# Layer 0's conditioning and the preparation in one block, with another order of copies and transposes

### What does this kernel compute?

```python
W = weight[subject_id]          # one of 8 matrices (256 x 256) for each batch row
b = bias[subject_id]
y = jnp.einsum('bnh,boh->bno', x, W) + b[:, None, :]
...
global_context = x.mean(axis=1, keepdims=True)   # x is the y above: sums over the 64 tokens
```

### Which lines change?

The two blocks of `prepare` and the block of `layer0_cond` become one block. The work of `prepare` on each engine is placed within that engine's order of work in the joined block: on TensorE behind the products of chunk 0, on VectorE behind its three matrix copies of chunk 0, on GpSimd at the start, on ScalarE the small loads at the start and the loads of the network's weights behind its copies of chunk 0. Its PSUM comes from the buffer of the transposes, and its tables lie behind the work buffers. TensorE transposes chunk c - 1 between the two halves of the products of chunk c. VectorE copies its three matrices of the next chunk ahead of, between and behind the additions and sums, and ScalarE copies its two between its copies of results. No arithmetic is changed.

```diff
-    with nc.psum_tensor("prep_psum", [P, 5, 512], F32) as ps:
-        with nc.Block() as block:
...
-        n_loads = 11
-        with nc.Block() as block:
...
+        ps_prep = [ps_turn[:, i // KD, i % KD] for i in range(4)]
+
+        @block.sync
+        def _(sp):
+            sp.dma_start(m.ids0[0:1, :], d.ids0.unsqueeze(0)).then_inc(sem.ids_loaded, 16)
+            load_x(sp, m, d, sem, 0)
+            for e in range(8):
+                sp.dma_start(m.cw[:, e], d.c0_wT[e].rearrange("(k p) o -> p k o", p=P)).then_inc(sem.cw_loaded, 16)
+            for c in range(1, NC):
+                load_x(sp, m, d, sem, c)
+
         @block.tensor
         def _(pe):
-            def pairs(c):
+            def pairs(c, half):
                 pe.wait_ge(sem.x_loaded[c], 16)
-                for q in range(PAIRS):
+                for q in (2 * half, 2 * half + 1):
...
             def turn(c):
                 pe.wait_ge(sem.tok_act, (c + 1) * PAIRS)
+                if c == 0:
+                    pe.wait_ge(sem.prepared, 1)
...
-            for c in range(NC):
-                pairs(c)
-                if c >= 1:
-                    turn(c - 1)
+
+            def prepare():
+                pe.wait_ge(sem.prep_pool, 5)
+                pe.wait_ge(sem.prep_load, 16 * N_LOADS)
+                nc.tensor.transpose(ps_prep[0][:, 0:NROWS], m.t_rows[:], m.ident[0:NROWS, 0:NROWS]).then_inc(sem.prep_pe, 1)
...
+            pairs(0, 0)
+            pairs(0, 1)
+            prepare()
+            for c in range(1, NC):
+                pairs(c, 0)
+                turn(c - 1)
+                pairs(c, 1)
             turn(NC - 1)
...
         @block.scalar
         def _(act):
+            act.wait_ge(sem.prep_pool, 4)
...
+                act.dma_start(dst, src).then_inc(sem.prep_load, 16)
             act.wait_ge(sem.ids_loaded, 16)
             act.wait_ge(sem.cw_loaded, 16 * 8)
-            for c in range(NC + 1):
+            for slot in COPIED["act"]:
+                own_matrix(act, nc.scalar.copy, 0, slot)
...
+                act.dma_start(dst, src).then_inc(sem.cn_loaded, 16)
+            for c in range(NC):
                 for q in range(PAIRS):
-                    if c < NC and q < 2:
-                        own_matrix(act, nc.scalar.copy, c, COPIED["act"][q])
-                    if c >= 1:
-                        act.wait_ge(sem.tok_mm, (c - 1) * PAIRS + q + 1)
-                        if c >= 3:
-                            act.wait_ge(sem.turn_mm, 2 * (c - 2))
-                        nc.scalar.copy(m.yt[:, (c - 1) % 2, q], ps_tok[:, q, 0:D]).then_inc(sem.tok_act, 1)
+                    act.wait_ge(sem.tok_mm, c * PAIRS + q + 1)
+                    if c >= 2:
+                        act.wait_ge(sem.turn_mm, 2 * (c - 1))
+                    nc.scalar.copy(m.yt[:, c % 2, q], ps_tok[:, q, 0:D]).then_inc(sem.tok_act, 1)
+                    if c + 1 < NC and q in (1, 2):
+                        own_matrix(act, nc.scalar.copy, c + 1, COPIED["act"][q - 1])
...
+            def prepare():
+                dve.wait_ge(sem.prep_pool, 5)
+                dve.wait_ge(sem.prep_load, 16 * N_LOADS)
...
+                nc.vector.memset(m.cond3[0:64, :], 0.0).then_inc(sem.prepared, 1)
...
+            def matrix(c, i):
+                if c < NC:
+                    own_matrix(dve, nc.vector.tensor_copy, c, COPIED["dve"][i])
+
             dve.wait_ge(sem.ids_loaded, 16)
             dve.wait_ge(sem.cw_loaded, 16 * 8)
+            for i in range(3):
+                matrix(0, i)
+            prepare()
             for c in range(NC + 1):
-                if c < NC:
-                    for slot in COPIED["dve"]:
-                        own_matrix(dve, nc.vector.tensor_copy, c, slot)
+                matrix(c + 1, 0)
                 if c >= 1:
                     at = c - 1
...
                           .then_inc(sem.y_added, 1)
+                matrix(c + 1, 1)
+                if c >= 1:
                     for h in range(KD):
...
                           .then_inc(sem.sums, 1)
+                matrix(c + 1, 2)
             dve.wait_ge(sem.sums, 2 * NC)
+            dve.wait_ge(own, n[0])
...
-    prepare(nc, m, d, sem)
     layer0(nc, m, d, sem)
```

More of the change, by code:

```diff
@@ L145, in load_x, with bias, layer0_cond @@
     sp.dma_start(m.X[:, :, ts(c, CH)], d.xT.rearrange("(k p) t -> p k t", p=P)[:, :, ts(c, CH)]).then_inc(sem.x_loaded[c], 16)
-def prepare(nc, m, d, sem):
+def bias(m, name, k=0, rows=P):
+    r = ROWS[name] + k
+    return m.biases[0:rows, r:r + 1]
+def layer0_cond(nc, m, d, sem):
     W = m.work
+    place(nc, m, "Y", [P, KD, T], F32, W)
     place(nc, m, "cw", [P, 8, KD, D], F32, W + 32 * KB)
@@ L157, in prepare @@
     m.l0_work = w
-    s = w
+    place(nc, m, "yt", [P, 2, PAIRS, D], F32, m.l0_work)
+    place(nc, m, "cwr", [P, BPC, KD, D], F32, m.l0_work + 16 * KB)
+    place(nc, m, "gsum", [P, KD, BATCH], F32, m.l0_work + 40 * KB)
+    s = m.l0_work + 42 * KB
     for name, rows, cols, dt in (("rows", NROWS, P, F32), ("lastcols", P, 2, F32),
@@ new lines, in layer0_cond, with copier, own_matrix @@
+    COPIED = {"pool": (0, 3, 6), "dve": (1, 4, 7), "act": (2, 5)}
+    N_LOADS = 11
+    def copier(slot):
+        return next(name for name, slots in COPIED.items() if slot in slots)
+    def own_matrix(eng, copy, c, slot):
+        name = copier(slot)
+        b = c * BPC + slot
+        e = eng.value_load(m.ids0[0:1, b:b + 1], min_val=0, max_val=7)
+        if c >= 1:
+            eng.wait_ge(sem.tok_mm, (c - 1) * PAIRS + slot // 2 + 1)
+        copy(m.cwr[:, slot].rearrange("p k o -> p (k o)"), m.cw[:, ds(e, 1)].rearrange("p n k o -> p (n k o)"))\
+            .then_inc(sem["cwr_" + name], 1)
@@ new lines, in layer0_cond, with _, turn @@
+    with nc.psum_tensor("l0_tok", [P, PAIRS, CH], F32) as ps_tok, nc.psum_tensor("l0_turn", [P, 2, KD, CH], F32) as ps_turn, \
+            nc.Block() as block:
+        ps_prep = [ps_turn[:, i // KD, i % KD] for i in range(4)]
[7 more added lines that the diff above has]
+                load_x(sp, m, d, sem, c)
+        @block.tensor
+        def _(pe):
+            def pairs(c, half):
+                pe.wait_ge(sem.x_loaded[c], 16)
+                for q in (2 * half, 2 * half + 1):
+                    if c >= 1:
+                        pe.wait_ge(sem.tok_act, (c - 1) * PAIRS + q + 1)
+                    for b in (2 * q, 2 * q + 1):
+                        name = copier(b)
+                        pe.wait_ge(sem["cwr_" + name], c * len(COPIED[name]) + COPIED[name].index(b) + 1)
+                    for k in range(KD):
+                        for b in (2 * q, 2 * q + 1):
+                            last = nc.tensor.matmul(ps_tok[ts(b % 2, SEQ), q, 0:D], m.X[:, k, ts(c * BPC + b, SEQ)], m.cwr[:, b, k],
+                                                    start=k == 0, stop=k == KD - 1)
+                    last.then_inc(sem.tok_mm, 1)
+            def turn(c):
+                pe.wait_ge(sem.tok_act, (c + 1) * PAIRS)
+                if c == 0:
+                    pe.wait_ge(sem.prepared, 1)
+                for h in range(KD):
+                    if c >= 2:
+                        pe.wait_ge(sem.y_added, 2 * (c - 2) + h + 1)
+                    for q in range(PAIRS):
+                        last = nc.tensor.transpose(ps_turn[:, c % 2, h, ts(q, P)], m.yt[:, c % 2, q, ts(h, P)], m.ident[:])
+                    last.then_inc(sem.turn_mm, 1)
+            def prepare():
+                pe.wait_ge(sem.prep_pool, 5)
+                pe.wait_ge(sem.prep_load, 16 * N_LOADS)
+                nc.tensor.transpose(ps_prep[0][:, 0:NROWS], m.t_rows[:], m.ident[0:NROWS, 0:NROWS]).then_inc(sem.prep_pe, 1)
@@ L216, in _ @@
                 pe.wait_ge(sem.prep_hot, 2)
                 for k in range(KD):
-                    nc.tensor.matmul(ps[:, 1, ts(k, BATCH)], m.t_b0tab[:, ts(k, P)], m.t_hot0[0:8, :], start=True, stop=True)
-                    nc.tensor.matmul(ps[:, 2, ts(k, BATCH)], m.t_b2tab[:, ts(k, P)], m.t_hot2[:], start=True, stop=True)
-                nc.tensor.matmul(ps[64:128, 3, 0:BATCH], m.t_betab[:], m.t_hot0[0:8, :], start=True, stop=True)\
+                    nc.tensor.matmul(ps_prep[1][:, ts(k, BATCH)], m.t_b0tab[:, ts(k, P)], m.t_hot0[0:8, :], start=True, stop=True)
@@ L221, in _ @@
+                    nc.tensor.matmul(ps_prep[2][:, ts(k, BATCH)], m.t_b2tab[:, ts(k, P)], m.t_hot2[:], start=True, stop=True)
+                nc.tensor.matmul(ps_prep[3][64:128, 0:BATCH], m.t_betab[:], m.t_hot0[0:8, :], start=True, stop=True)\
                   .then_inc(sem.prep_pe, 1)
[L223 to L232, removed]
+            pairs(0, 0)
@@ new lines, in _ @@
+            pairs(0, 1)
[4 more added lines that the diff above has]
+                pairs(c, 1)
+            turn(NC - 1)
+        @block.gpsimd
+        def _(pool):
+            pool.memset(m.ident[:], 1.0).then_inc(sem.prep_pool, 1)
+            pool.memset(m.t_ones[:], 1.0)
```

(92 more changed lines are left out.)

### Where does the old version spend its time?

One profiled execution on the slowest core, in us unless ns is written; L12 is line 12 of the kernel. 1 busy time (PEld: TensorE's weight loads), 2 busy tenths in 40 slices (PEclk: granted clock), 3 DMA queues, 4 the chain that ended last, 5 costly groups with the idle time before them and its releaser, 6 DMA issues. The chain is left out here.

```text
span 1410.2 us, 22400 instructions
## 1 busy us (share of the span) xinstructions
PE 1182.8 (84%) x6575; PEld 866.0 (61%) x6584; DVE 764.2 (54%) x1485; ACT 702.9 (50%) x1384; POOL 448.2 (32%) x406
## 2 busy tenths in 40 slices
PE   3679998364976754999999899999999669999993
PEld 2533333121444532878877677777777569999993
DVE  2424447797988855443433134333433569777771
ACT  2324444473976541543542345543444368677762
POOL 2200000485337655100000222233332244555554
PEclk9999999686989886999999999999999879999997
DMA  6000000100001005123120400111113984455543
GB/s 202 1 0 1 0 1 1 59 1 0 0 1 59 1 0 179 61 90 89 59 59 0 83 23 20 36 45 45 45 54 116 276 279 82 81 87 87 86 63 39
DMA packets 79344, 85.05 MB, mean 60 GB/s; under 512 B 15405, under 2 KB 72229, under 8 KB 79141
## 3 DMA queue, kind: packets, MB, share of 16 engines
q1 hardware_dynamic: 56610, 52.08, 13.1%
q0 software_dynamic: 16608, 27.08, 9.5%
q10 hardware_dynamic: 6050, 4.99, 1.1%
HBM read 52.79 MB, written 31.33 MB: 60 GB/s over the span
## 5 line engine op out<-in xcount | busy, mean ns | idle before, releaser
L1885 POOL DMA_INDIRECT out<-eo,zw x78 | 133.6, 1713 | 121.4 <-DMA out<-eo,zw 96.3
L74 PE MATMUL ex_h<-zxH,w1c 128*128 128x256 f32 x624 | 123.8, 291 | 3.1 <-DVE w1c L2002 1.6
L1482 PE MATMUL l_e<-w2F,h3a 128*64 128x256 f32 x1024 | 115.8, 381 | 0.7 <-issue 0.7
L74 PE MATMUL ex_o<-ewHL,exH 128*128 x624 | 114.0, 283 | 0.0
L74 PEld LDWEIGHTS ex_h<-zxH,w1c 128*128 128x128 f32 x624 | 101.5, 194 | 4.9 <-DVE w1c L2002 3.0
L1137 ACT ACTIVATE h2H__5095<-l_h,biases 128x512 fp32r<-128x512 f32 x64 | 44.1, 690 | 112.8 <-PE l_h L74 108.5
L74 PEld LDWEIGHTS ex_o<-ewHL,exH 128*128 128x128 f32 x624 | 97.3, 192 | 0.0
L1799 POOL COPY w2F<-we 128x512 f32 x64 | 38.6, 618 | 178.5 <-PE l_e L1482 166.2
L1482 PEld LDWEIGHTS l_e<-w2F,h3a 128*64 128x64 f32 x1024 | 71.8, 137 | 38.0 <-issue 2.6
L416 PE MATMUL l_h<-Y,cnw 128*128 128x512 f32 x192 | 90.5, 615 | 4.1 <-PEq L303 4.1
L1026 PE MATMUL l_o<-gH,w_out 128*128 128x512 f32 x128 | 60.3, 471 | 37.0 <-POOL gL L967 36.9
(11 more groups left out here) (317 smaller groups left out, 3125.0 us busy)
## 6 DMA issues: line engine op xcount, KB each, us to landing
cw<-in_c_w SPq DMA_DIRECT2D x64, 256.0 KB, 3.0
zr<-z_rows SPq DMA_DIRECT2D x78, 129.0 KB, 2.1
z_rows<-pad SPq DMA_DIRECT2D x32, 258.0 KB, 5.9
ew<-in_ew POOLq DMA_DIRECT2D x12, 512.0 KB, 10.9
X<-in_xT SPq DMA_DIRECT2D x8, 512.0 KB, 11.1
out<-xt ACTq DMA_DIRECT2D x8, 512.0 KB
cw<-in_c_wT SPq DMA_DIRECT2D x8, 256.0 KB, 6.8
raw_w<-in_f_w SPq DMA_DIRECT2D x2, 1024.0 KB, 6.5
```

The source lines that it names most:

```text
L74: last = nc.tensor.matmul(out, weights[a], data[b], start=start and n == 0, stop=stop and n == len(PARTS) - 1)
L1482: last = nc.tensor.matmul(ps_e[ts(b % 2, SEQ), q % 2, 0:D], m.h3a[:, k, ts(b, SEQ)], w2[q % 2][:, k, columns(b)], start=k == 0, stop=k == ...
L1885: pool.indirect_dma_start(out, bass.IndirectOffsetOnAxis(ap=m.zw[:, t // 2 % KEPT, t % 2, 1:2].bitcast(I32), axis=0), m.eo[:, t % RING], N ...
```

### What were the times without the change?

| | us |
|---|---|
| median of 3 runs (1411.81 to 1414.11) | 1413.26 |
| the profiled execution's own time | 1412.13 |
| its span in the profile | 1410.2 |
| TensorE busy in the span | 1182.8 |
| VectorE busy in the span | 764.2 |
| ScalarE busy in the span | 702.9 |
| GpSimd busy in the span | 448.2 |

### Faster or slower?

The time fell from 1413.68 us (median of 4 runs) to 1395.13 us (1391.55 to 1396.64, 4 runs): 18.5 us less. The time lies inside the predicted range, near the forecast of 1398 us.

The account below looks back on a forecast made before the run. TensorE's products waiting for VectorE's copies bound the first 84 us; chunk 1 near 26.5 us, seven chunks to 63 us and 4.5 us more start layer 0's network at 68 us, 15 us earlier: 1398 us, between 1390 and 1405.

Parts of the forecast that it names:

- The products wait for VectorE, which adds and sums a whole chunk before it copies for the next.: First 84 us: TensorE's chunk products wait 19.1 us for VectorE's matrix copies; the new order removes this.
- The first product comes at about 16 us instead of 22.85 us.: Kernel start: copies may start once eight loads have landed, at about 15 us; first product at about 16 us.
- The preparation then stands between chunk 0 and chunk 1: After chunk 0 (about 6 us): the preparation's 4.5 us hold VectorE's chunk 1 copies; chunk 1 starts near 26.5 us.
- early start: First product at about 16 us instead of 22.85 us; mostly given back by chunk 1's start near 26.5 us.
- A chunk costs TensorE's own work: Conditioning: copies and transposes run inside the next chunk's products; 5.2 us a chunk, seven chunks 36.5 us, to 63 us.
- the forecast 68 us: Start of layer 0's network: about 68 us instead of 83.57 us.
- About 4.5 us for the last transposes, additions and sums.: End of the conditioning, after the seven chunks end at 63 us: about 4.5 us more before layer 0's network.
- Nearly all of the lead reaches the end.: From layer 0's network on: what follows depends on it in order, so nearly all of 15 us reaches the end.
- The strongest way to a slower kernel: Clock: one more 35 us slice at 0.6 instead of 0.9 costs about 17 us, giving 1416 us; slower by over 0.2%: 0.03.
- The forecast of 15 us: Layer 0's network starts 15 us earlier, at about 68 us instead of 83.57 us; nearly all should reach the end.

Follow-up runs that it names:

- second trace: The unaltered whole change, run and traced once more beside the new order alone: 1390.32 us against 1410.6 us, ratio 0.9862.
- the first trace: The whole change as first profiled against the kernel before: profiled execution 1394.27 us, median 1395.13 us against 1413.68 us.
- the five traces with the joined block: Whole change (1395.13 us), again (1390.32 us), joined block alone (1410.16 us), whole change with VectorE's order put back (1400.25 us) or transposes put back (1395.95 us).

### Why the forecast came out right, and which term was off

The main cause of the measured 18.5 us is the order of work inside the conditioning, not the joining of the blocks: a chunk of 512 tokens took 4.63 us after the change instead of 7.26 us. With the new order alone, and the preparation left ahead in its own two blocks, the kernel took 1390.14 us against 1411.41 us (ratio 0.9851, 0.9821 to 0.9881), as large a fall as the whole change (0.9852). With the joined block alone and the old order it took 1410.16 us (ratio 0.9991, 0.9974 to 1.0008). Side by side once more, the whole change and the new order alone both came to 0.9862.

- *The products wait for VectorE, which adds and sums a whole chunk before it copies for the next.* Right. Before, a chunk took 7.26 us, of which TensorE waited 2.56 us for that copy. Of the 19.1 us that the forecast put down to this order, 15.3 us were such waits, six of them; the other 3.8 us were the wait for the very first copies. The wait was one arc of a ring: the products of a chunk, the transposes of the chunk before, VectorE's additions and sums on them, VectorE's copies, the products of the next chunk. With only VectorE's order put back a chunk took 5.52 us, with only the transposes put back behind the products 5.21 us, with neither put back 4.63 us.
- *The first product comes at about 16 us instead of 22.85 us.* Right: 16.77 us, and 16.59 us in a second trace.
- *The preparation then stands between chunk 0 and chunk 1, which starts near 26.5 us, so that the early start is mostly given back.* Right for the start: 26.27 us. "Mostly" was still too little, as the forecast had no term for a fall of the clock behind the preparation. With the joined block alone chunk 1 started at 27.06 us, ran at a granted clock of 0.50 (6.45 us instead of 3.67 us), and layer 0's network, which follows the conditioning, started at 84.9 us, 1.3 us later than before. In the whole change the first trace was spared that, the second was not, and their network started at 63.08 and 66.39 us; with the order alone it was 65.55 and 64.68 us. The early start, which the forecast credited with about 2 us (26.5 us against 22.85 + 9.50 - 3.67 = 28.7 us before), was worth nothing that the times show.
- *A chunk costs TensorE's own work, (33.2 + 8.5) / 8 = 5.2 us.* This is the term that was mis-sized: it measured 4.63 us. The sum took busy time for a rate. Its rows held two slow chunks, chunk 0 and the one at 50.43 us that took 5.36 us instead of 3.67 us as the granted clock fell to 0.50 (a mean of 419 ns for a product where the median was 379 ns), and the busy times of products and transposes overlap. One chunk's own pieces in the timeline of before were at hand: 3.67 us of products and 1.09 us of transposes, 4.76 us, and the overlap takes that to 4.63 us. Over seven chunks the 0.57 us are 4.0 us, most of the 4.9 us between the forecast 68 us and the 63.08 us seen.
- *About 4.5 us for the last transposes, additions and sums.* Near: 63.08 us less the end of the last products at 58.88 us is 4.2 us.
- *Nearly all of the lead reaches the end.* Right in kind: of 20.5 us, 17.7 us reached it in the first trace. Most of the rest was lost at the start of layer 2, where the products of the last matrix had kept 1.1 us less of the lead than its loads and ran at the low clock (1.97 us instead of 1.08 us). The change does not cost this each time: in the second trace a lead of 17.2 us at the network was 22.7 us at the end. What makes the lead wander between executions stays open.
- *The strongest way to a slower kernel, one more slice at a low granted clock.* It did not come as a whole slice: the mean granted clock was 0.932 after and 0.935 before. It came in small: behind the preparation the granted clock fell to 0.50 in four of the five traces with the joined block, at a price of 1.7 us where half a chunk ran so (3.68 us instead of 1.95 us) and 2.8 us where a whole one did.

The forecast of 15 us was thus right in its main mechanism, the order. Two of its terms were off in opposite directions and partly cancelled: the chunk's cost hid 4.0 us of the gain, and the early start promised about 2 us that did not show.

### What carries over to other kernels?

Where engines pass a chunk round in a ring, read the period from two repeats of the same line in the timeline and compare it with the pieces of the engine that should set it; busy time summed over a stretch overstates that engine when its records overlap or the stretch holds work at the low clock. An earlier start is worth only what the next fixed piece of work leaves of it: price the work that has moved behind the first chunk before the gain ahead of it. When a change joins two ideas, time each alone; here one brought all of the gain that could be measured, and the other, the larger edit, none.

### What did the runs show of the hardware?

The speed of TensorE in its first 15 us of work differed between executions of the same kernel. Chunk 0 of the changed kernel took 5.66 us in one trace and 6.49 us in the other. That it began at the lower level is read from its products, which took up to 690 ns where the median of the kernel was 379 ns; the granted clock reads 1.00 over chunk 0 in both. The first half of chunk 1, behind a wait of 2.34 us in both, took 1.95 us and 3.68 us: the granted clock was 1.00 (2.4 GHz) in the one and 0.50 (1.2 GHz) in the other. In the two traces of the new order alone, with the preparation ahead of the conditioning and no break behind chunk 0, the granted clock stayed at 1.00 from chunk 1 to the end of the conditioning. The Trainium skill (TensorE: Matmul & The Clock Gate, What's actually happening) says that the monitor behind this clock runs free of the kernel's start, so that the rise falls elsewhere from run to run; the 5.66 us and 6.49 us of chunk 0 in the two traces agree with that.

A VectorE copy of 128 x 512 floats took 427 ns in the median and up to 836 ns in the steady part of the changed kernel, where some of GpSimd's copies ran at the same time (613 ns at least, 670 ns at most). In the kernel before, from 36 us on, none of VectorE's ran beside one of GpSimd's, and VectorE's took 428 ns at most and GpSimd's 615 ns. The Trainium skill (GPSIMD Engine Reference, Specifications) says that GpSimd shares its interfaces to SBUF with VectorE; the longer copies agree with it. No run tried those copies apart, and no product of the changed kernel waited for one of them behind the start of chunk 1.
